# A graph convolution that scales its product, and not its sum, by the inverse degree

## The diff under test

VectorE no longer scales the sum. ScalarE copies the sum to `mean_t` unscaled; TensorE keeps the bias and the own rows' product in a PSUM tile of their own, `ps_own_y` (one buffer), and the sum's product alone in `ps_y`; ScalarE copies `ps_own_y` to `own_y`; VectorE multiplies `ps_y` by the inverse degree of each node, a column of `t["inv_in"]` that has stood in SBUF since before, and adds `own_y` (four instructions, one for each window); ScalarE applies ReLU in SBUF. The load of the inverse degrees is left out in this convolution and stays in the second. TensorE's products move from lag 4 to lag 5, ScalarE's copies of `own_t` from 3 to 4, the stores from 5 to 7.

```diff
--- before.py
+++ after.py
@@ -1454,7 +1454,7 @@
     gather = Gather(nc, z, t, sb, sems, "in", 0, table, D)
     hot = sb("hot", [P, 2, G, W])
     own, late, full = sb("own", [W, 4, G, D]), sb("late", [W, 4, G, D]), sb("full", [W, 2, G, D])
-    inv, mean_t = sb("inv", [P, 4, GN]), sb("mean_t", [P, 2, GN])
+    inv, mean_t = sb("inv", [P, 4, GN]) if last else None, sb("mean_t", [P, 2, GN])
     own_t = sb("own_t", [P, 2, GN])
     ps_sum, ps_own, ps_y = [ps(f"sum{k}") for k in range(2)], ps("own"), [ps(f"y{k}") for k in range(2)]
     made, weighed, summed, mean_sb, turned, turned_sb, product, stored = (sems(n) for n in (
@@ -1476,7 +1476,8 @@
         new, inp = sb("new", [W, 4, G, D]), sb("inp", [W, 4, G, D])
         ps_inp = [ps(f"inp{k}") for k in range(2)]
         joined, kept = sems("inp_made"), sems("inp_kept")
-        mats = ("L2_f_lwT", "L2_f_rwT")
+        own_y, ps_own_y = sb("own_y", [W, 2, G, D]), ps("own_y")
+        own_product, own_kept, mixed = sems("own_product"), sems("own_kept"), sems("mixed")
         bias = 3
     NS = len(ps_sum)
     with nc.Block() as block:
@@ -1488,12 +1489,13 @@
                 load_group(sp, late, dram["sums"][0][0:z.npad, :], late_in, i, c)
                 wait(sp, turned, g - 4 + 1)
                 load_group(sp, own, table, own_in, i, c)
+                if not last:
+                    return
                 wait(sp, mean_sb, g - 4 + 1)
                 sp.dma_start(inv[:, c % 4, :], dram["inv_rows"].rearrange("(g n) -> g n", n=GN)[g].partition_broadcast(P)).then_inc(inv_in[c % 4], 16)
-                if last:
-                    wait(sp, resid, g - 4 + 1)
-                    load_group(sp, xs, dram["x2"], x_in, i, c)
-                    load_group(sp, inp, dram["inp"], x_in, i, c)
+                wait(sp, resid, g - 4 + 1)
+                load_group(sp, xs, dram["x2"], x_in, i, c)
+                load_group(sp, inp, dram["inp"], x_in, i, c)
 
             def store(i, c):
                 g, r = group(i, c), c % 4
@@ -1507,7 +1509,7 @@
                     sp.dma_start(group_rows(dram["h"])[g], new[:, r, :, :]).then_inc(out[r], 16)
                     sp.wait_ge(kept, g + 1)
                     sp.dma_start(group_rows(dram["inp"])[g], inp[:, r, :, :]).then_inc(out[r], 16)
-            steps(sp, [(9 if last else 5, store), (0, load)], 0, z.ng, NRING)
+            steps(sp, [(9 if last else 7, store), (0, load)], 0, z.ng, NRING)
             wait_stores(sp, z, out, 32)
 
         @block.gpsimd
@@ -1538,7 +1540,17 @@
                 dve.wait_ge(inv_in[c % 4], loaded_count(z, i, c, 4))
                 wait(dve, product, g - 2 + 1)
                 dve.tensor_tensor(mean_t[:, c % 2, :], ps_sum[c % NS][:, 0:GN], inv[:, c % 4, :], ALU.mult).then_inc(mean_sb, 1)
-            stages = [(2, place), (2, self_edges), (3, mean)]
+
+            def mix(i, c):
+                g, r = group(i, c), c % 4
+                dve.wait_ge(product, g + 1)
+                dve.wait_ge(own_kept, g + 1)
+                wait(dve, stored, g - 4 + 1)
+                for w in range(G):
+                    ins = dve.scalar_tensor_tensor(new[:, r, w, :], ps_y[c % 2][0:W, w * D:(w + 1) * D], t["inv_in"][:, bass.ds(g * G + w, 1)],
+                                                   own_y[:, c % 2, w, :], ALU.mult, ALU.add)
+                ins.then_inc(mixed, 1)
+            stages = [(2, place), (2, self_edges), (6, mix)]
             if last:
                 def residual(i, c):
                     g, r = group(i, c), c % 4
@@ -1570,7 +1582,7 @@
             def copy_own(i, c):
                 g = group(i, c)
                 act.wait_ge(turned, g + 1)
-                wait(act, product, g - 2 + 1)
+                wait(act, product if last else own_product, g - 2 + 1)
                 act.activation(own_t[:, c % 2, :], ps_own[:, 0:GN], ACT.Copy).then_inc(turned_sb, 1)
             listing = (0, lambda i, c: gather.indices(act, i, c, summed))
             if last:
@@ -1595,14 +1607,27 @@
                         act.activation(heads[:, r, w, :], ps_w[w % 2][0:W, 0:HT], ACT.Copy).then_inc(heads_sb, 1)
                 stages = [listing, (6, normalize), (3, copy_own), (8, copy_heads), (7, copy_new)]
             else:
-                def relu(i, c):
+                def keep_products(i, c):
                     g, r = group(i, c), c % 4
                     wait(act, out[r], uses(i, c, 4) * 32)
                     act.wait_ge(joined, g + 1)
                     act.activation(inp[:, r, :, :].rearrange("p w f -> p (w f)"), ps_inp[c % 2][0:W, :], ACT.Copy).then_inc(kept, 1)
-                    act.wait_ge(product, g + 1)
-                    act.activation(new[:, r, :, :].rearrange("p w f -> p (w f)"), ps_y[c % 2][0:W, :], ACT.Relu).then_inc(stored, 1)
-                stages = [listing, (4, relu), (3, copy_own)]
+                    act.wait_ge(own_product, g + 1)
+                    wait(act, mixed, g - 2 + 1)
+                    act.activation(own_y[:, c % 2, :, :].rearrange("p w f -> p (w f)"), ps_own_y[0:W, :], ACT.Copy).then_inc(own_kept, 1)
+
+                def copy_sum(i, c):
+                    g = group(i, c)
+                    act.wait_ge(summed, g + 1)
+                    wait(act, product, g - 2 + 1)
+                    act.activation(mean_t[:, c % 2, :], ps_sum[c % 2][:, 0:GN], ACT.Copy).then_inc(mean_sb, 1)
+
+                def relu(i, c):
+                    g, r = group(i, c), c % 4
+                    act.wait_ge(mixed, g + 1)
+                    flat = new[:, r, :, :].rearrange("p w f -> p (w f)")
+                    act.activation(flat, flat, ACT.Relu).then_inc(stored, 1)
+                stages = [listing, (4, copy_own), (4, copy_sum), (5, keep_products), (6, relu)]
             steps(act, stages, 0, z.ng, NRING)
 
         @block.tensor
@@ -1635,8 +1660,22 @@
                     for w in range(G):
                         ins = pe.matmul(ps_inp[c % 2][0:W, w * D:(w + 1) * D], own_t[:, c % 2, w * W:(w + 1) * W], wts["L2_fc_wT"][:, :], start=True, stop=True)
                     ins.then_inc(joined, 1)
+                    wait(pe, own_kept, g)
+                    pe.matmul(ps_own_y[0:W, :].rearrange("p (w f) -> p w f", w=G), t["ones"][0:96, 0:W],
+                              t["bias3"][:, bias * D:(bias + 1) * D].unsqueeze(1).to_broadcast([96, G, D]), start=True, stop=False)
+                    for w in range(G):
+                        ins = pe.matmul(ps_own_y[0:W, w * D:(w + 1) * D], own_t[:, c % 2, w * W:(w + 1) * W], wts["L2_f_rwT"][:, :],
+                                        start=False, stop=(w == G - 1))
+                    ins.then_inc(own_product, 1)
+                    pe.wait_ge(mean_sb, g + 1)
+                    wait(pe, mixed, g - 2 + 1)
+                    for w in range(G):
+                        ins = pe.matmul(ps_y[c % 2][0:W, w * D:(w + 1) * D], mean_t[:, c % 2, w * W:(w + 1) * W], wts["L2_f_lwT"][:, :],
+                                        start=True, stop=True)
+                    ins.then_inc(product, 1)
+                    return
                 pe.wait_ge(mean_sb, g + 1)
-                wait(pe, joined if last else stored, g - 2 + 1)
+                wait(pe, joined, g - 2 + 1)
                 parts = [mean_t, own_t]
                 pe.matmul(ps_y[c % 2][0:W, :].rearrange("p (w f) -> p w f", w=G), t["ones"][0:96, 0:W],
                           t["bias3"][:, bias * D:(bias + 1) * D].unsqueeze(1).to_broadcast([96, G, D]), start=True, stop=False)
@@ -1645,7 +1684,7 @@
                         ins = pe.matmul(ps_y[c % 2][0:W, w * D:(w + 1) * D], parts[k][:, c % 2, w * W:(w + 1) * W], wts[name][:, :],
                                         start=False, stop=(w == G - 1 and k == len(mats) - 1))
                 ins.then_inc(product, 1)
-            stages = [(4, multiply), (3, add_up), (3, turn)]
+            stages = [(4 if last else 5, multiply), (3, add_up), (3, turn)]
             if last:
                 def turn_new(i, c):
                     g = group(i, c)
```

## The computation

```python
def _sage_conv(h, src, dst, lw, lb, rw, n_nodes):
    msg = h[src]
    summed = jax.ops.segment_sum(msg, dst, num_segments=n_nodes)
    cnt = jax.ops.segment_sum(jnp.ones_like(dst, dtype=h.dtype), dst, num_segments=n_nodes)
    agg = summed / jnp.maximum(cnt, 1.0)[:, None]
    return agg @ lw.T + lb + h @ rw.T
inp = x @ fc_w.T + fc_b
h = jax.nn.relu(_sage_conv(x, src, dst, f_lw, f_lb, f_rw, n_nodes))   # the convolution of this case
h = _sage_conv(h, src, dst, n_lw, n_lb, n_rw, n_nodes)
return jax.nn.relu(h + inp)
```

## Baseline

| what | value |
|---|---|
| median of three runs | 6354.36 us (6346.65 to 6370.91) |
| profiled execution | 6379.26 us, its span 6377.6 us |
| first gather to last product of the first convolution | 3546.1 to 4165.7 us |
| busy over the whole span: TensorE, VectorE, ScalarE, GpSimd | 84%, 78%, 58%, 67% |
| granted TensorE clock, mean of the span | 0.932 |
| VectorE `mean_t`, each group | 625 ns |
| ScalarE copies of `own_t`, `inp`, `new`, each group | 543, 597, 597 ns |
| TensorE products into `ps_y` beside the bias, each group | 16 matmuls of 272 ns |

### One profiled run, no edit

How to read it: one execution, slowest core, us unless ns; L and a number is a source line. 1 busy time by engine, 2 the same in 40 slices (tenths; PEclk the granted TensorE clock), 3 DMA queues, 4 the chain that set the end, 5 groups by cost and what they waited for, 6 DMA issues and landing times. The chain is left out here.

```text
span 6377.6 us, 142438 instructions
## 1 busy us (share of the span) xinstructions
PE 5354.6 (84%) x33332; PEld 3967.1 (62%) x33333; DVE 4979.6 (78%) x18648; ACT 3671.1 (58%) x10368; POOL 4299.5 (67%) x4060
## 2 busy tenths in 40 slices
PE   4888877289999588888888688869999899999995
PEld 1443333156666466666666588867778577777774
DVE  9998888389999488888887344457877698888895
ACT  4766666156666377777777233336666455555553
POOL 2777777578887578788886676757777455555552
PEclk9999999589999799999999899989999899999997
DMA  5400000079998699999997799989999565555662
GB/s 193 165 1 1 1 1 1 8 216 274 271 271 258 175 241 247 242 242 244 239 240 187 199 261 259 260 222 315 321 315 306 147 176 161 165 160 161 165 170 85
DMA packets 700236, 1206.22 MB, mean 189 GB/s; under 512 B 124791, under 2 KB 357591, under 8 KB 700017
## 3 DMA queue, kind: packets, MB, share of 16 engines
q1 hardware_dynamic: 563536, 934.56, 50.2%
q0 software_dynamic: 136480, 269.34, 16.9%
HBM read 784.62 MB, written 418.96 MB: 189 GB/s over the span
## 5 line engine op out<-in xcount | busy, mean ns | idle before, releaser
L983 POOL TENSOR_TENSOR l_rstd<-l_rstd,pow 112x4 f32<-112x4 f32 x336 | 413.0, 1229 | 572.4 <-DVE l_rstd L978 567.7
L994 ACT ACTIVATE l_new<-l_res,l_shift,l_rstd 112x128 f32<-112x128 f32 x1344 | 552.9, 487 | 250.3 <-DVE l_shift L988 246.3
L1017 POOL DMA_INDIRECT l_rows_in<-heads_rows,l_idx_in x448 | 547.1, 1221 | 130.8 <-issue 125.6
L616 POOL DMA_INDIRECT edges_dst<-carry_r,idx x432 | 424.8, 983 | 242.9 <-issue 242.0
L1017 POOL DMA_INDIRECT l_rows_in<-in_x,l_idx_in x448 | 494.5, 1104 | 130.4 <-issue 124.0
L1017 POOL DMA_INDIRECT l_rows_out<-other_rows,l_idx_out x448 | 484.1, 1081 | 136.5 <-issue 125.2
L1017 POOL DMA_INDIRECT l2a_rows_in<-x_rows,l2a_idx_in x448 | 434.5, 970 | 173.1 <-issue 161.6
L503 DVE CUSTOM_DVE_ANT_0 junk<-hotw,ps_rank 128x448 f32<-128x448 bf16 x864 | 501.5, 614 | 63.1 <-PE ps_rank L571 62.3
L1017 POOL DMA_INDIRECT l2b_rows_in<-h_rows,l2b_idx_in x448 | 455.7, 1017 | 132.2 <-issue 127.4
L1017 POOL DMA_INDIRECT l_rows_in<-own_rows,l_idx_in x448 | 455.6, 1017 | 129.7 <-issue 116.2
L457 ACT ACTIVATE to_win<-iota_win,past_win 128x448 bf16<-128x448 f16 x810 | 494.0, 654 | 71.7 <-PEq L171 64.9
(11 more groups left out here) (456 smaller groups left out, 17025.7 us busy)
## 6 DMA issues: line engine op xcount, KB each, us to landing
state_rows<-l_state SPq DMA_DIRECT2D x112, 469.0 KB, 4.4
heads_rows<-l2b_heads SPq DMA_DIRECT2D x112, 455.0 KB
l_late<-late_dst SPq DMA_DIRECT2D x224, 224.0 KB
x_rows<-l_new SPq DMA_DIRECT2D x224, 224.0 KB
own_rows<-l_tab SPq DMA_DIRECT2D x112, 448.0 KB
other_rows<-l_tab SPq DMA_DIRECT2D x112, 448.0 KB
l_other<-other_rows SPq DMA_DIRECT2D x112, 448.0 KB
l_own<-own_rows SPq DMA_DIRECT2D x112, 448.0 KB
```

Of the source, the lines that this page charges most:

```text
L616: pool.indirect_dma_start(dram["edges"][k], bass.IndirectOffsetOnAxis(ap=idx[:, r, k:k + 1], axis=0), carry[:, r, k, :], None, bounds_chec ...
L983: pool.tensor_tensor(self.rstd[:, b, :], self.rstd[:, b, :], self.t["pow"][0:W, 0:G], ALU.pow).then_inc(self.rstd_ready, 1)
L994: ins = act.activation(out[:, w, :], r[:, w, :], ACT.Identity, scale=self.rstd[:, b, w:w + 1], bias=self.shift[:, b, w:w + 1])
L1017: pool.indirect_dma_start(self.rows[:, r, w, :], None, self.table, bass.IndirectOffsetOnAxis(ap=self.idx[:, r, w:w + 1], axis=0)).then_inc ...
```

## Forecast, written ahead of the run

TensorE's wait for ScalarE's copy bounds layer 2's first convolution, then GpSimd's gathers. Gathers 27 us shorter and an end even to 3 us better: 6354 less 27 to 30, so 6326 us, range 6306 to 6348.

## On the chip

Change in run time: -0.49%.

The changed kernel takes 6328.93 us (median of six runs, 6316.39 to 6334.75) against 6361.54 us for the kernel before (6346.65 to 6370.91): ratio 0.9951, 95% interval 0.9938 to 0.9964, 32.6 us less. Five further runs gave 6325.51 us against 6363.70 us, ratio 0.9947 (0.9934 to 0.9961). It is faster by about half a per cent.

What follows compares the result with a forecast made beforehand.

Steps and rivals of the forecast that it cites:

- What the change removes: Layer 2's first convolution: TensorE's idle time, 74.8 us in 112 groups, is almost all one wait for ScalarE's copy; multiplying later removes it.
- Where the gain stops: Same convolution: GpSimd comes next, its 448 gathers taking 575 us from first to last, 27 less than the 602 before.
- TensorE's time for a group without the wait: TensorE in that convolution: work unchanged, so a group falls from 5.4 us to about 4.75.
- The length of a gather: GpSimd's gathers there: 970 ns becomes 988, as mixes bring VectorE to about 55% busy; 448 x 1.283 = 575 us.
- The end of the stage: Last gather to last product, 17 us before: backlog goes, products come a step later; about even, perhaps 3 us better.
- The dropped load: Load of inverse degrees, 229 of 1,400 KB a group: dropping it shortens nothing by itself.
- The way to the other side: Two more handovers a group: late own_kept or mixed holds TensorE 0.9 us, where 0.67 is taken off; 6380 us.
- The sum of the forecast: Whole kernel: 6354 less 27 to 30 us from the gather run and stage end, so 6326 us, 0.45% faster.

## Review

### Why the prediction was right, and which of its steps missed

The main cause of the 32.6 us is that TensorE no longer waits for ScalarE's copy of the turned own rows. Before, the copy was asked for at the end of one step and needed at the start of the next; TensorE was idle 74.8 us there. When in the kernel before only the copy, the scaling of the sum, the products and what follows them were moved one step later, it took 6326.85 us (ratio 0.9941), the whole gain. With only the new scaling and no load, but the products in the old step, it took 6360.16 us (0.9997), and the 74.8 us of waiting were back.

- **What the change removes.** The forecast named this wait, from the groups by line, as TensorE's limit. Right: when in the kernel before a quarter of the gathers was taken off GpSimd (SyncE loaded as many other rows instead), nothing was gained (6357.19 us, 0.9992).
- **Where the gain stops.** The forecast said that GpSimd comes next and that of the removed wait only some 27 us of the gather run would arrive. Right: it shrank by 30.2 us, from 602.2 to 572.0. TensorE now waits 66.7 us in front of the sums (21.8 us before), mostly for gathered rows. With three gathers of four on GpSimd the changed kernel took 6254.76 us, with TensorE 100% busy.
- **TensorE's time for a group without the wait.** The forecast took the idle time off, 5.4 less 0.67, and said 4.75 us. This step missed: it is 4.50 us. The kernel before with only these steps moved later shows it, in TensorE's timeline, in the starts of the `ps_inp` products where rows were there in time:

```profile
3807.70 1.04 PE L1636 MATMUL l2a_ps_inp<-w_L_fc_wT,l2a_own_t 128*112 128x128 f32 x8
3808.58 0.38 PE L1641 MATMUL l2a_ps_y<-bias,ones 96*112 96x512 bf16 x1
...
3811.82 0.55 PE L1627 MATMUL l2a_ps_own<-ident,l2a_own 112*128 112x112 f32 x4
3812.20 1.04 PE L1636 MATMUL l2a_ps_inp<-w_L_fc_wT,l2a_own_t 128*112 128x128 f32 x8
```

  The kernel before, in the same view, with the wait:

```profile
3800.41 1.12 PE L1636 MATMUL l2a_ps_inp<-w_L_fc_wT,l2a_own_t 128*112 128x128 f32 x8 [0.71 <-ACT l2a_own_t L1574]
3801.37 0.38 PE L1641 MATMUL l2a_ps_y<-bias,ones 96*112 96x512 bf16 x1
...
3804.61 0.55 PE L1627 MATMUL l2a_ps_own<-ident,l2a_own 112*128 112x112 f32 x4
3805.86 1.13 PE L1636 MATMUL l2a_ps_inp<-w_L_fc_wT,l2a_own_t 128*112 128x128 f32 x8 [0.71 <-ACT l2a_own_t L1574]
```

  5.45 us became 4.50, so a wait that shows as 0.71 us of idle time cost 0.95. The other 0.24 us is overlap of matmuls that is lost at the wait: without it the products start 0.38 us after the turn, while the turn's last matmul still has 0.17 us to run, and with it they start after its end; and the eight `ps_inp` products then take 0.96 us to the next instruction instead of 0.88. The Trainium skill, "TensorE: Matmul & The Clock Gate", section "Step-by-step: what each phase is for", says that the drain of one matmul overlaps the fill of the next in a stream, and that a single one cannot hide its drain. The trace agrees, with these 0.17 us. Over all groups 0.67 us of idle time cost 0.92 us each, some 102 us and not 75; that is what the stage of the kernel before loses (644.4 us down to 542.1) when the changed kernel also has only three gathers of four on GpSimd. The miss did not reach the sum, since GpSimd's larger time per group stood there.
- **The length of a gather.** The forecast raised it from 970 to 988 ns, because gathers seemed to lengthen with VectorE's busy share. Size and reason missed: it is 975 ns with VectorE at 53% busy (982 ns in a second trace), but 969 ns at 50% with only the new scaling, and 959 ns at 61% with three gathers a group. The part about hardware below has what the traces show instead. The term still came out at 575 us against 572.0 measured, and part of that is luck: 1.28 us pass from one gather's start to the next's as forecast, but as 0.975 and a pause of 0.305 us, where the forecast had 0.988 and 0.295.
- **The end of the stage.** Forecast about even, perhaps 3 us better: it is 6.2 us better, 11.2 instead of 17.4 us from last gather to last product. Its size varies between traces: 10.3 to 13.7 us in the four with late products and four gathers, 16.9 to 20.8 us in the four where TensorE sets the pace. So the backlog was worth more than the extra step costs.
- **The dropped load.** Forecast to be worth nothing. Right: with it put back the changed kernel took 6316.02 us, and the gather run 573.1 us, with a DMA share of 0.96 against 0.80.
- **The way to the other side.** The forecast's strongest rival was that the new handovers between the engines hold TensorE 0.9 us a group. They do not: idle time before `ps_inp` is 0.0 and VectorE waits 9.0 us in all before its mixes. VectorE and ScalarE are 52% and 55% busy, under the 65% that the forecast allowed them.

The sum of the forecast, 27 to 30 us, is 35.3 us in the traces (30.2 of gathers and 6.2 at the end, less 1.1 between last product and next stage) and 32.6 us in the medians. The same stretch in the other three traces with late products and four gathers is 31.8 to 38.0 us shorter than before.

### What to carry to other kernels

When an engine waits once in every step for a copy that another engine makes between the steps, move the consumer one step later before anything else is rebuilt: here shifts in the lists of stages gave all of the gain, and the scaling, the extra PSUM tile and the saved load gave nothing measurable. Then look at the engine that is next: a wait of 75 us, which cost some 102, was removed and some 33 us arrived, because GpSimd's gathers, at 1.28 us each, stood right behind. To learn in one run who holds a stage, take a quarter of one engine's work away and see whether the time moves.

### What the runs showed of the hardware

- **A gather lengthens beside one kind of VectorE instruction.** Sorted by what VectorE ran during their first 0.94 us, the gathers from 3600 to 4000 us of the changed kernel fall into two kinds: of 215 beside nothing or anything but the self edges (`l2a_full`, which reads two SBUF tiles) none takes over 0.96 us, mean 0.944; of 97 beside the self edges 47 take over 1.0 us, up to 1.38, mean 1.044. In the kernel before it is 0 of 184 and 28 of 112. The new mixes, which read PSUM and one SBUF tile, left the gathers alone: 78 gathers beside a mix only have a mean of 0.944 us. Above all it matters when the self edges begin. Over the whole stage 48 gathers had that moment 0.10 to 0.55 us behind their own start, and each of them took over 1.0 us (mean 1.19) and ended 0.89 to 0.91 us after the self edges began. None of the 31 gathers in which the self edges began 0.56 to 0.94 us in took over 0.96 us. In the kernel before it is 28 of 28, with the same 0.89 to 0.91 us, and none of 54. All lengthening together is some 14 of the 572 us. This is read from traces; no run changed the self edges, or `l2a_hot`, which always runs just ahead of them. Gathers of the changed kernel, in the timeline (start, length):

```profile
3840.29 1.38 POOL L1017 DMA_INDIRECT l2a_rows_in<-x_rows,l2a_idx_in  x1 [0.30 <-issue]
...
3840.78 1.14 DVE L1533 SCALAR_TENSOR_TENSOR l2a_full<-l2a_own,n_self,l2a_late 112x128 f32<-112x128 f32 x4
```

  Two more, in the same view:

```profile
3800.14 1.14 DVE L1533 SCALAR_TENSOR_TENSOR l2a_full<-l2a_own,n_self,l2a_late 112x128 f32<-112x128 f32 x4
...
3800.73 1.10 POOL L1017 DMA_INDIRECT l2a_rows_in<-x_rows,l2a_idx_in  x1 [0.30 <-issue]
...
3804.62 1.13 DVE L1533 SCALAR_TENSOR_TENSOR l2a_full<-l2a_own,n_self,l2a_late 112x128 f32<-112x128 f32 x4
3804.63 0.94 POOL L1017 DMA_INDIRECT l2a_rows_in<-x_rows,l2a_idx_in  x1 [0.30 <-ACT l2a_idx_in L1011]
```

  The first of these two began while the self edges ran and took 1.10 us; the second began with them and kept its 0.94 us. The Trainium skill, "SBUF — State Buffer", section "SBUF: two separate sides", says that VectorE and GpSimd share a pair of ports, which one of them holds for a whole instruction, a VectorE instruction with two SBUF inputs against a GpSimd one that reads SBUF. The traces agree for the mixes, with one SBUF input, and for the gathers that the self edges lengthened; but about half of the gathers beside self edges kept 0.94 to 1.0 us, and `l2a_hot`, with two SBUF inputs as well, lengthened none of the 36 gathers that it alone overlapped.
- **The untouched second convolution varies.** Its gathers took 735.5 us from first to last before, 740.4 us after, 736.1 us with the load put back and 724.2 us with only the later step; over all eight traces they took 722.3 to 740.4 us. Single traces of the same code differ by over half the gain, so the stage is to be compared by itself and the whole by its medians.
